# Experts of a routed feed-forward layer padded to 128 slots instead of 256, with rebuilt routing and one conversion on ScalarE

## The chip, the cores and the metric

One NeuronCore of a Trainium2 chip runs the whole program. The metric is the time of one execution on the device, in microseconds (us); smaller is better. The engines are named as in the profile: PE (TensorE, the matrix engine; PEld are its weight loads), DVE (VectorE), ACT (ScalarE), POOL (GpSimd, which here also issues the indexed DMAs) and SP (SyncE, which issues the plain DMAs).

## The reference

64 images become 64 x 37 = 2368 tokens of 192 numbers. After a patch embedding and an attention block comes a transformer block whose feed-forward part has 8 experts, of which each token uses the best two:

```python
def _moe_mlp(xn, gate_w, w1, b1, w2, b2):
    logits = xn @ gate_w                                   # (2368, 8)
    top_logits, top_idx = jax.lax.top_k(logits, TOP_K)     # 2 of 8
    top_gates = jax.nn.softmax(top_logits, axis=-1)
    gates = jnp.zeros((T, EXPERTS), xn.dtype).at[jnp.arange(T)[:, None], top_idx].set(top_gates)
    h = jax.nn.gelu(jnp.einsum('td,edh->teh', xn, w1) + b1, approximate=False)   # hidden width 768
    y = jnp.einsum('teh,ehd->ted', h, w2) + b2
    return jnp.einsum('ted,te->td', y, gates)
h = h + attention(layernorm(h))          # 12 heads of 16
x = x + _attention(_layer_norm(x, ...))  # second attention
return h + (x + _moe_mlp(_layer_norm(x, ...)))
```

So there are 2 x 2368 = 4736 pairs of a token and an expert.

## The kernel before

The program has three stages, written out by hand for each engine, with semaphores between them. The first two (embedding, then two attention layers over 22 tiles of 111 tokens) take the span up to about 430 us, and the change leaves them alone. It concerns the third.

**Routing.** With the logits of all tokens in SBUF, DVE finds the two best experts of every token (`find`, L912 to L918, 8 x 22 = 176 numbers a partition), PE counts tokens per expert with a triangular matrix (L567), and DVE turns the counts into a slot for each pair (L946 to L976). A slot belongs to an expert's region; each region is rounded up to whole tiles of `ST` = 256 slots. Nearly every one of these DVE operations is issued by `link`, which waits until it is finished before the next. Two one-hot tables in 16 bits are then built: which group of 128 slots a pair falls in (`where16`, 44 x 52 = 2288 numbers a partition, L989 to L995), and which place in that group (`slot16`, 44 tables of 128, L998). POOL multiplies the first with the gates (L1307, L1310) and DVE waits for it before it overwrites the table. PE multiplies the tables (L634, L642), so that DVE can write `row_of`, the row of the token that each slot holds (L1012), and `gate_of` (L1016). `etab` (L1004) holds the expert of each tile.

**Tiles.** `NS` = 26 tiles of 256 slots follow, each made of `SUB` = 2 halves of 128. The count is the worst case, (4736 + 8 x 255) / 256 rounded down, and all 26 are run whatever the routing. For tile s: POOL gathers its rows, one indexed DMA per half (`gather_x`, L1322, from `xrows` into `xs`); PE transposes them (`slot_t`, L585, 6 of 128 columns) and ACT copies the result to SBUF (`slot_ev`, L1185 and L1186); PE multiplies with the first weights (`slot_h`, L599, 6 chunks of 5 products of 256 columns); ACT applies the activation to 1536 numbers a partition (`hidden`, L1192, into `h32`); DVE splits that into a high half in 16 bits (L1022, into `hh`) and the rest (L1024, into `hl`), in `split_h`; PE multiplies both with the second weights (`slot_y`, L612, 36 products of 192 columns, and 2 for the bias at L617); DVE scales with the gate (`gate_y`, L1031, one operation per half); and POOL adds the rows into the output by one indexed DMA per half (`scatter_y`, L1333, into `out`).

What sets the order: PE runs, for each s, `slot_t(s + 1)`, `slot_h(s)`, `slot_y(s - 2)`. POOL runs `gather_x(s + 2)` and then `scatter_y(s - 3)`, in one queue. `h32` is a single buffer, so the activation of a tile waits for the split of the one before. A scatter waits until every scatter before it has landed, since rows are added to in memory:

```python
def scatter_y(s_):
    pool.wait_ge(y_ev, s_ + 1)
    if s_ >= 1:
        pool.wait_ge(y_out, 16 * SUB * s_)
```

`gate_y(s)` waits for the landing of scatter s - 2, since `yg` has two buffers. Steps 4 to 23 are a loop on PE; the rest is written out.

## Time and profile before

| | us |
|---|---|
| median of 3 runs | 669.48 (668.65 to 675.2) |
| profiled execution, its own time | 677.94 |
| its span (first to last instruction) | 676.0 |
| from the first operation of the routing (429.86) to the first product of tile 0 (475.91) | 46.05 |
| from there to the end of the span | 200.1 |
| PE busy | 587.1 (87%) |
| DVE busy | 383.3 (57%) |
| POOL busy | 345.9 (51%) |
| ACT busy | 238.5 (35%) |

Times inside the program are counted from the span's start. In a timeline, a row is: start in us, duration in us, engine, line of the kernel, operation, output<-inputs, shape, how many are merged into the row, and in brackets how long the engine was idle before it and what released it. PEclk is the clock that TensorE was granted, 1.00 being 2.4 GHz and 0.50 being 1.2 GHz. "issue" is time in which an engine waited for nothing that the profile shows.

### The profile page before, as it was taken

How to read it: one execution, taken by the hardware profiler on the slowest of the kernel's cores; microseconds unless marked ns; L12 is line 12 of the kernel's file. 1: busy time of each engine (PE TensorE's matmuls, PEld its weight loads, DVE VectorE, ACT ScalarE, POOL GpSimd, SP SyncE). 2: the span in 40 equal slices, each digit the busy share in tenths (PEclk: the TensorE clock that was granted, in tenths of full speed). 3: DMA queues.
4: the chain of work that ended last, by engine and by line, in shares of the span. 5: the costliest groups of instructions: out<-in, count | busy, mean ns of one | idle time of the engine just before them, and what ended most of it. 6: DMA issues, size and time to landing. Idle time of an engine off the chain costs nothing.

```text
span 676.0 us, 20207 instructions
## 1 busy us (share of the span) xinstructions
PE 587.1 (87%) x7240; PEld 514.2 (76%) x7241; DVE 383.3 (57%) x869; ACT 238.5 (35%) x501; POOL 345.9 (51%) x530
## 2 busy tenths in 40 slices
PE   5798999999999699999999996206899999999981
PEld 5798888778787488888888885105788889898870
DVE  2343368787887245767777763576345354444540
ACT  0001145545443216565656543100443333333310
POOL 1343036565655320444444546352568888888653
PEclk9899599999999659999999997556899999999996
DMA  5646001122120000213023102100133433433232
GB/s 166 235 161 184 11 1 48 47 81 59 47 81 14 1 1 3 63 34 83 12 81 93 40 13 69 42 0 18 53 43 56 57 58 53 62 54 58 41 36 24
DMA packets 30416, 38.64 MB, mean 57 GB/s; under 512 B 3970, under 2 KB 24939, under 8 KB 30378
## 3 DMA queue, kind: packets, MB, share of 16 engines
q1 hardware_dynamic: 20394, 27.90, 13.9%
q0 software_dynamic: 9984, 10.23, 10.3%
q8 instruction: 24, 0.39, 0.2%
q14 instruction: 14, 0.11, 0.1%
HBM read 29.06 MB, written 9.06 MB: 56 GB/s over the span
## 4 chain that ended last, share of the span: by engine, by line
PE 46%; DMA 15%; issue 12%; POOL 10%; DVE 9%; ACT 6%; SPq 1%; DVEq 1%; POOLq 0%; ACTq 0%
DMA out<-wqka,row_of 12%; PE psum L384 9%; POOL out L1333 7%; PE psum L403 6%; PE psum L352 5%; PE psum L441 5%; DVE mx L757 3%; PE psum L599 3%; PE psum L424 3%; DMA embbuf<-in_x 2%; PE psum L457 2%; PE psum L465 2%; ACT ptbuf L1106 2%; DVE wqka L1031 2%; PE psum L492 2%
## 5 line engine op out<-in xcount | busy, mean ns | idle before, releaser
L1224 POOL TENSOR_SCALAR vareps<-meanvar 111x1 f32<-111x1 f32 x88 | 32.1, 365 | 165.1 <-DVE meanvar L700 165.1
L1333 POOL DMA_INDIRECT out<-wqka,row_of x52 | 93.4, 1797 | 33.3 <-DVE wqka L1031 19.9
L1106 ACT ACTIVATE ptbuf<-psum 111x666 f32<-111x666 f32 x88 | 59.0, 723 | 104.1 <-PE psum L441 104.1
L757 DVE TENSOR_REDUCE mx<-psum 111x6 f32<-111x666 f32 x88 | 70.5, 842 | 21.3 <-PE psum L424 21.3
L1031 DVE TENSOR_SCALAR wqka<-psum,gate_of 128x192 f32<-128x192 f32 x52 | 19.4, 413 | 88.9 <-DMA out<-wqka,row_of 78.6
L599 PE MATMUL psum<-wqka,w1ah 128*128 128x256 f16 x312 | 60.4, 275 | 0.2 <-issue 0.2
L1192 ACT ACTIVATE qxbuf<-psum 128x1536 f32<-128x1536 f32 x26 | 37.7, 1452 | 61.8 <-PE psum L599 50.0
L352 PE MATMUL psum<-embbuf 128*111 128x192 f32 x264 | 48.4, 347 | 11.1 <-DMA embbuf<-in_x 10.9
L1228 POOL TENSOR_TENSOR rstd<-vareps,half 111x1 f32<-111x1 f32 (+1 forms) x88 | 52.8, 600 | 5.9 <-POOL vareps L1224 1.4
L352 PEld LDWEIGHTS psum<-embbuf 128*111 128x111 f32 x264 | 46.0, 189 | 12.8 <-issue 12.4
L612 PE MATMUL psum<-w2h,wqkb 128*128 x312 | 51.2, 246 | 0.0
L1185 ACT COPY wqka<-psum 128x768 f16<-128x768 f16 x26 | 20.8, 798 | 85.5 <-PE psum L585 85.5
L424 PE MATMUL psum<-ktbuf,qt 32*111 32x111 f32 x1056 | 41.8, 283 | 7.1 <-DVE ktbuf L746 3.5
L384 PE MATMUL psum<-xt_a,wqka 128*128 128x111 f32 x264 | 43.4, 304 | 3.2 <-ACT xt_b L1089 2.0
L424 PEld LDWEIGHTS psum<-ktbuf,qt 32*111 32x111 f32 x1056 | 34.7, 183 | 14.9 <-issue 12.0
L1243 POOL TENSOR_TENSOR h<-h,onorm 111x192 f32<-111x192 f32 x22 | 13.3, 604 | 60.9 <-DVE onorm L772 60.9
L599 PE MATMUL psum<-xl,w1bl 66*128 66x256 f16 x156 | 43.2, 277 | 0.0
L405 PE MATMUL psum<-xt_a,wqkb 64*128 64x111 f32 x264 | 43.2, 300 | 0.0
L403 PE MATMUL psum<-oall,wqkb 64*128 64x111 f32 x264 | 43.2, 300 | 0.0
L599 PE MATMUL psum<-wqka,w1bh 128*128 128x256 f16 x156 | 42.9, 275 | 0.0
L599 PE MATMUL psum<-wqka,w1al 128*128 128x256 f16 x156 | 42.8, 274 | 0.0
L384 PEld LDWEIGHTS psum<-xt_a,wqka 128*128 128x128 f32 x264 | 35.8, 205 | 8.4 <-issue 4.5
(186 smaller groups left out, 1517.3 us busy)
## 6 DMA issues: line engine op xcount, KB each, us to landing
embbuf<-in_x SPq DMA_DIRECT2D x11, 666.0 KB, 3.9
embbuf<-in_w SPq DMA_DIRECT2D x24, 192.0 KB, 3.9
embbuf<-in_w SPq DMA_DIRECT2D x8, 576.0 KB, 4.2
embbuf<-in_w SPq DMA_DIRECT2D x8, 384.0 KB, 3.4
xrows<-xall SPq DMA_DIRECT2D x10, 144.0 KB, 1.9
out<-h SPq DMA_DIRECT2D x2, 432.0 KB, 3.1
out<-wqka,row_of POOLq DMA_INDIRECT x52, 3.6
wqka<-in_wqk_a SPq DMA_DIRECT2D x1, 768.0 KB
```

The costliest lines, as they stand in the source:

```text
L352: last = nc.tensor.matmul(allbanks[6 + j % 2][0:TT, 0:DIM], patches[:, p, j, c, :], wemb[:, c, :], start=(c == 0), stop=(c == KC - 1))
L384: nc.tensor.matmul(ps[:, m * TT:(m + 1) * TT], wqka[:, l, c0:c0 + P], xx[:, p, :], start=(m == 0), stop=False, skip_group_check=True)
L403: nc.tensor.matmul(q_ps[:, m * TT:(m + 1) * TT], wqkb[D1:P, l, m * P:(m + 1) * P], xt_c[D1:P, p, :], start=False, stop=True, skip_group_ch ...
L405: last = nc.tensor.matmul(k_ps[:, m * TT:(m + 1) * TT], wqkb[0:D1, l, m * P:(m + 1) * P], xt_a[0:D1, p, :], start=False, stop=True, skip_g ...
L424: last = nc.tensor.matmul(s_ps[0:TT, i, m * TT:(m + 1) * TT], qt[r0:r0 + SLOT, p, m, :], kt[r0:r0 + SLOT, p, m, :], start=True, stop=True)
L599: last = nc.tensor.matmul(o, w[0:k, bass.ds(w1o + c * P, P)], xx, start=(n == 0), stop=(n == len(terms) - 1))
L612: nc.tensor.matmul(ps_y[:, j * DIM:(j + 1) * DIM], a[:, n:n + P], w[:, bass.ds(w2o + c * DIM, DIM)], start=(c == 0 and j == 0 and a is hh[ ...
L757: last = V.tensor_reduce(mx[:, :].rearrange("p (i c) -> p i c", c=SLOT)[:, i:i + 2, 0:MT], s_ps[0:TT, i:i + 2, 0:MT * TT].rearrange("p i ( ...
L1106: A.activation(pt[:, i:i + 2, :], s_ps[0:TT, i:i + 2, 0:MT * TT], ACT.Exp, scale=HD ** -0.5).then_inc(s["exp"], 1)
L1192: A.activation(h32, psum[:, 3 * p:3 * p + 3, :].rearrange("p b n -> p (b n)"), ACT.Gelu, scale=1.0 / (XS * W1S)).then_inc(gelu, 1)
L1228: pool.tensor_tensor(rstd[:, which, bass.ds(t, 1)], vareps[:, which, p:p + 1], half[:, :], ALU.pow).then_inc(rstd_in[which], 1)
L1333: pool.indirect_dma_start(out, bass.IndirectOffsetOnAxis(ap=row_of[:, a:a + 1], axis=0), yg[:, s_ % 2, j, :], None, bounds_check=last_row, ...
```

## The change

Expert regions are rounded up to 128 slots instead of 256. There are now 44 groups of 128 slots instead of 52 (`NA`), in 18 tiles of two halves (`PAIRS`) and 8 tiles of one half after them; `NS` is 26 as before. An expert's slots begin in whole tiles of two halves, and its last odd group lies in a tile of one. Every step of a tile takes `width(s)` halves. The tiles 16 and later are written out on every engine, for their number of halves is a constant there.

The high half of the activation is written by ACT instead of DVE, right behind the activation and ahead of `slot_ev`. The two table products with the gates move from POOL to DVE, behind `row_of`; the product with the partition number moves from DVE to ACT. The one-hot tables are built from 16-bit inputs, `slot16` by 4 operations of 11 x 128 numbers instead of 44 of 128. `etab` is computed behind the gate tables, from two comparisons instead of one. `find` has one operation less; most waits in the routing are put where a result is needed.

```diff
-NS = (2 * IMAGES * TOK + EXPERTS * (ST - 1)) // ST
+NA = (2 * IMAGES * TOK + EXPERTS * (P - 1)) // P
+PAIRS = (NA - EXPERTS) // SUB
+NS = PAIRS + NA - SUB * PAIRS
-NA = NS * SUB
+def width(s_):
+
+    return SUB if not isinstance(s_, int) or s_ < PAIRS else 1
...
-                for j in range(SUB):
+                for j in range(width(s_)):
...
-                    o = ps_h(p)[:, c * ST:(c + 1) * ST]
+                    o = ps_h(p)[:, c * ST:c * ST + n1]
...
-            with pe.Fori(4, NS - 3, 2) as s_:
+            with pe.Fori(4, PAIRS - 2, 2) as s_:
                 both(s_, 0)
                 both(s_ + 1, 1)
...
+            for s_ in range(PAIRS - 2, NS - 1):
+                both(s_, s_ % 2)
...
-                link(V.tensor_scalar(onehot, onehot, -float(EXPERTS), float(EXPERTS), ALU.mult, ALU.add))
-                link(V.tensor_tensor(onehot, onehot, rc("iota"), ALU.add))
-                link(V.tensor_reduce(gm[:, 3, :], onehot, AX, ALU.min))
-                link(V.tensor_tensor(onehot, rc("iota"), wide(gm[:, 3, :]), ALU.is_equal))
+                link(V.tensor_tensor(onehot, onehot, rc("order"), ALU.mult))
+                link(V.tensor_reduce(gm[:, 3, :], onehot, AX, ALU.max))
+                link(V.tensor_tensor(onehot, onehot, wide(gm[:, 3, :]), ALU.is_equal))
...
-            for n in range(NR):
-                V.tensor_scalar(slot16[n // NT][:, n % NT, :], iota16[:, :], place_in[:, n:n + 1], None,
+            for n in range(0, NR, NS16):
+                V.tensor_tensor(slot16[n // NT][:, n % NT:n % NT + NS16, :],
+                                iota16[:, :].rearrange("p (a b) -> p a b", a=1).to_broadcast([TT, NS16, P]),
+                                place_in[:, n:n + NS16].rearrange("p (n a) -> p n a", a=1).to_broadcast([TT, NS16, P]),
...
             def split_h(s_, p):
-                dve.wait_ge(gelu, s_ + 1)
-                if not isinstance(s_, int) or s_ >= 2:
-                    dve.wait_ge(y_done, s_ - 1)
-                V.tensor_copy(hh[p], h32).then_inc(hi_done, 1)
+                h1, high, low = (used(v, s_) for v in (h32, hh[p], hl[p]))
                 dve.wait_ge(hi_done, s_ + 1)
-                V.tensor_tensor(hl[p], h32, hh[p], ALU.subtract).then_inc(split, 1)
+                V.tensor_tensor(low, h1, high, ALU.subtract).then_inc(split, 1)
...
             def hidden(s_, p):
                 act.wait_ge(h_done, s_ + 1)
+                if isinstance(s_, int) and s_ == 0:
+                    act.wait_ge(gates_ready, 2)
...
+                act.wait_ge(gelu, s_ + 1)
+                if not isinstance(s_, int) or s_ >= 2:
+                    act.wait_ge(y_done, s_ - 1)
+                A.copy(used(hh[p], s_), used(h32, s_)).then_inc(hi_done, 1)
...
-                    pool.wait_ge(y_out, 16 * SUB * s_)
-                for j in range(SUB):
+                    pool.wait_ge(y_out, 16 * ahead(s_))
+                for j in range(width(s_)):
```

The order of DVE from the slot of each pair to `row_of`, before (embbuf and oall hold the one-hot tables, gm the slots, found and free are small):

```order
L985 TENSOR_SCALAR sub_of<-gm 111x44
L986 TENSOR_SCALAR sub_of<-sub_of 111x44
L987 SCALAR_TENSOR_TENSOR place_in<-sub_of,gm 111x44
L989 TENSOR_TENSOR embbuf<-wqkb,sub_of 111x2288
L992 TENSOR_SCALAR embbuf<-embbuf,wqkb 111x2288
L995 TENSOR_TENSOR embbuf<-embbuf,wqkb 111x2288
L998 TENSOR_SCALAR embbuf<-iota,place_in 111x128 x22
L998 TENSOR_SCALAR oall<-iota,place_in 111x128 x22
L1002 TENSOR_TENSOR wva<-wqkb,small 1x208
L1003 TENSOR_REDUCE etn<-wva 1x26
L1004 TENSOR_SCALAR etab<-etn 1x26
L1007 COPY found<-psum 128x104
```

The same place in the changed kernel:

```order
L1052 TENSOR_SCALAR ratio<-gm 111x44
L1053 TENSOR_SCALAR sub_of<-ratio 111x44
L1054 TENSOR_TENSOR qxbuf<-tables,sub_of 111x1936
L1056 SCALAR_TENSOR_TENSOR place_in<-sub_of,gm 111x44
L1059 TENSOR_TENSOR embbuf<-qxbuf,tables 111x1936
L1061 TENSOR_TENSOR embbuf<-tables,place_in 111x1408 x2
L1061 TENSOR_TENSOR oall<-tables,place_in 111x1408 x2
L1067 COPY found<-psum 128x88
```

The large operation at L992 is gone from DVE, 44 small ones have become 4, and `etab` (L1002 to L1004 before) has moved behind `row_of`.

The order of ACT in two written-out steps of the changed kernel, tile 17 (two halves) and tile 18 (one half), with the gather's copy of tiles 19 and 20 between (qxbuf on the left of ACTIVATE is `h32`, ptbuf and qxbuf on the left of CAST are `hh`):

```order
L1275 ACTIVATE qxbuf<-psum 128x1536
L1280 CAST ptbuf<-qxbuf 128x1536
L1266 COPY wqka<-psum 128x3x128
L1267 COPY xl<-psum 64x128
L1275 ACTIVATE qxbuf<-psum 128x6x128
L1280 CAST qxbuf<-qxbuf 128x6x128
L1266 COPY wqka<-psum 128x3x128
L1267 COPY xl<-psum 64x128
```

The CAST rows stood on DVE before (L1022). They are now between the activation and the copy of the next tile's rows.

POOL's queue at the change from two halves to one in the changed kernel (ptbuf and ktbuf receive gathers, out receives scatters):

```order
L1414 DMA out<-wqka,row_of 2698x192 x2
L1403 DMA ptbuf<-xrows,row_of 128x192
L1414 DMA out<-wqka,row_of 2698x192 x2
L1403 DMA ktbuf<-xrows,row_of 128x192
L1414 DMA out<-wqka,row_of 2698x192
L1403 DMA ptbuf<-xrows,row_of 128x192
L1414 DMA out<-wqka,row_of 2698x192
L1403 DMA ktbuf<-xrows,row_of 128x192
```

Before, every one of these rows was a pair (x2); the rows of scatters stay as many as the tiles.

## Rows read from the trace of the kernel before

**Rows 1.** The page, part 2: TensorE's granted clock in 40 equal slices.
```profile
PEclk9899599999999659999999997556899999999996
```

**Rows 2.** Busy time by stretch: in the tiles, and at the end.
```profile
576.00:604.00 28.00, 28.00 (x299) 25.03 (x298) 13.54 (x17) 10.09 (x13) 23.12 (x17) 1.00 0.39 57
650.00:676.00 26.00, 8.84 (x100) 7.69 (x97) 4.85 (x8) 0.58 (x1) 10.30 (x7) 0.76 0.27 28
```

**Rows 3.** Timeline of PE: transposes, first products, second products of one step.
```profile
480.90 0.50 PE L585 MATMUL psum<-identh,ptbuf 128*128 128x128 f16 x6
481.23 0.38 PE L599 MATMUL psum<-wqka,w1ah 128*128 128x256 f16 x2
...
484.53 0.50 PE L585 MATMUL psum<-identh,ktbuf 128*128 128x128 f16 x6
...
488.19 0.34 PE L612 MATMUL psum<-w2h,qxbuf 128*128 x2
...
491.53 0.51 PE L585 MATMUL psum<-identh,ptbuf 128*128 128x128 f16 x6
```

**Rows 4.** Timeline of POOL, DVE and ACT over one step in the loop.
```profile
576.84 2.07 POOL L1333 DMA_INDIRECT out<-wqka,row_of  x1 [0.30 <-DVE wqka L1031]
579.21 1.58 POOL L1333 DMA_INDIRECT out<-wqka,row_of  x1 [0.30 <-issue]
581.10 1.09 POOL L1322 DMA_INDIRECT ptbuf<-xrows,row_of  x1 [0.30 <-issue]
582.49 1.04 POOL L1322 DMA_INDIRECT ptbuf<-xrows,row_of  x1 [0.31 <-issue]
...
575.80 0.74 DVE L1031 TENSOR_SCALAR wqka<-psum,gate_of 128x192 f32<-128x192 f32 x2 [3.59 <-DMA out<-wqka,row_of]
576.46 0.95 DVE L1022 CAST qxbuf<-qxbuf 128x1536 f16<-128x1536 f32 x1
577.44 1.76 DVE L1024 TENSOR_TENSOR wqkb<-qxbuf 128x1536 f16<-128x1536 f32 x1
...
579.32 1.45 ACT L1192 ACTIVATE qxbuf<-psum 128x1536 f32<-128x1536 f32 x1 [2.24 <-PE psum L599]
583.00 0.80 ACT L1185 COPY wqka<-psum 128x768 f16<-128x768 f16 x1 [2.23 <-PE psum L585]
```

**Rows 5.** Timeline of POOL at the end: the last scatters.
```profile
661.79 1.55 POOL L1333 DMA_INDIRECT out<-wqka,row_of  x1 [0.30 <-issue]
666.08 1.55 POOL L1333 DMA_INDIRECT out<-wqka,row_of  x1 [2.74 <-DMA out<-wqka,row_of]
667.93 1.55 POOL L1333 DMA_INDIRECT out<-wqka,row_of  x1 [0.30 <-issue]
```

**Rows 6.** Timeline of DVE through the routing.
```profile
429.86 0.34 DVE L912 TENSOR_REDUCE gm<-qxbuf 111x22 f32<-111x176 f32 x1
...
438.32 0.34 DVE L946 COPY wqka<-psum 111x176 f32<-111x176 f32 x1 [0.18 <-PE psum L567]
...
444.41 0.19 DVE L985 TENSOR_SCALAR sub_of<-gm 111x44 f32<-111x44 f32 x1
...
456.25 2.54 DVE L995 TENSOR_TENSOR embbuf<-embbuf,wqkb 111x2288 f16<-111x2288 f16 x1 [3.92 <-POOL oall L1310]
458.70 3.66 DVE L998 TENSOR_SCALAR embbuf<-iota,place_in 111x128 f16<-111x128 f16 x22
...
467.50 0.21 DVE L1012 SCALAR_TENSOR_TENSOR row_of<-found,free 128x52 int32<-128x52 f32 x1
```

**Rows 7.** Timeline of PE from the gate product to the first tile.
```profile
467.97 1.74 PE L642 MATMUL psum<-oall 111*128 111x104 f16 x22
472.40 0.66 PE L585 MATMUL psum<-identh,ptbuf 128*128 128x128 f16 x6 [2.69 <-DMA ptbuf<-xrows,row_of]
474.92 0.82 PE L585 MATMUL psum<-identh,ktbuf 128*128 128x128 f16 x6 [1.86 <-DMA ktbuf<-xrows,row_of]
475.91 0.61 PE L599 MATMUL psum<-wqka,w1ah 128*128 128x256 f16 x2 [0.17 <-issue]
```

More of the change, by code:

```diff
@@ L55, with ahead, ahead_by_parity @@
 CHUNKS = ((0, 6), (6, 6), (12, 5), (17, NT - 17))
+def width(s_):
+    return SUB if not isinstance(s_, int) or s_ < PAIRS else 1
+def ahead(s_):
+    if isinstance(s_, int):
+        return SUB * min(s_, PAIRS) + max(s_ - PAIRS, 0)
+    return SUB * s_
+def ahead_by_parity(s_, p):
+    if isinstance(s_, int):
+        return sum(width(i) for i in range(p, s_, 2))
+    return s_ - p
 def inside(t, off):
@@ L943, in _ @@
-            tiles, before, through, start = (small[:, i, :] for i in range(4))
-            dve.wait_ge(ranked, 1)
-            flat = "p t e -> p (t e)"
-            link(V.tensor_copy(cnt[:, :, :].rearrange(flat), bank[1][0:TT, 0:NT * EXPERTS]))
-            for e in range(EXPERTS):
-                last = V.tensor_tensor_scan(place[:, :, e:e + 1].rearrange("p t a -> p (t a)"),
-                                            rc("ones").rearrange("p a t -> p (a t)"),
-                                            cnt[:, :, e:e + 1].rearrange("p t a -> p (t a)"), 0.0,
-                                            ALU.mult, ALU.add)
@@ L952, in _ @@
-            link(last)
+            parts, before, through = (small[:, i:i + 2, :] for i in (0, 2, 4))
+            start, limit, shift, step_to, single_to = (small[:, i, :] for i in range(6, 11))
+            base = small[:, 11, 0:1]
             def down(a, n):
@@ new lines, in _ @@
+            held = mark(V.tensor_tensor(filled, down(start, 2 * MAXT), rc("thr"), ALU.is_gt))
+            dve.wait_ge(gchain, counted)
+            for e in range(3):
+                prefix(e)
+            dve.wait_ge(gchain, held)
+            of_tiles = mark(V.tensor_reduce(parts.rearrange("p i e -> p e i"),
+                                            filled.rearrange("p e (i k) -> p e i k", i=2), AX, ALU.add))
+            for e in range(3, 5):
+                prefix(e)
+            dve.wait_ge(gchain, of_tiles)
@@ new lines, in _ @@
+            odd = mark(V.tensor_tensor(parts[:, 0, :], parts[:, 0, :], parts[:, 1, :], ALU.subtract))
+            for e in range(5, 7):
+                prefix(e)
+            dve.wait_ge(gchain, odd)
+            under = mark(V.tensor_tensor(
+                lower.rearrange("p (i e) f -> p i e f", i=2),
+                parts.rearrange("p i (a f) -> p i a f", a=1).to_broadcast([TT, 2, EXPERTS, EXPERTS]),
+                rc("tri8").rearrange("p (i e) f -> p i e f", i=1).to_broadcast([TT, 2, EXPERTS, EXPERTS]), ALU.mult))
@@ new lines, in _ @@
+            moved = mark(V.tensor_tensor(shift, shift, limit, ALU.subtract))
+            dve.wait_ge(gchain, begun)
+            over = mark(V.tensor_tensor(cnt[:, :, :], place[:, :, :], across(limit, TT, NT), ALU.is_ge))
+            dve.wait_ge(gchain, over)
+            link(V.tensor_tensor(cnt[:, :, :], cnt[:, :, :], across(shift, TT, NT), ALU.mult))
+            link(V.tensor_tensor(place[:, :, :], place[:, :, :], cnt[:, :, :], ALU.add))
+            chosen = [mark(V.tensor_tensor(one_hot[:, :, :], one_hot[:, :, :], place[:, :, :], ALU.mult))
+                      for one_hot in (first, second)]
@@ L1040, in _ @@
             split_h(3, 1)
[L1041 removed]
+            with dve.Fori(2, PAIRS - 3, 2) as s_:
                 for p in range(2):
@@ L1044, in _ @@
                     split_h(s_ + p + 2, p)
-            gate_y(NS - 2, 0)
-            gate_y(NS - 1, 1)
+            for s_ in range(PAIRS - 2, NS):
+                gate_y(s_, s_ % 2)
+                if s_ + 2 < NS:
+                    split_h(s_ + 2, s_ % 2)
         @block.scalar
@@ L1204, in _ @@
                     slot_ev(s_ + p + 2, p)
-            hidden(NS - 2, 0)
-            hidden(NS - 1, 1)
+            for s_ in range(PAIRS - 2, NS):
+                hidden(s_, s_ % 2)
+                if s_ + 2 < NS:
+                    slot_ev(s_ + 2, s_ % 2)
         @block.gpsimd
@@ L1319, in gather_x @@
                     pool.wait_ge(tt_done, s_ - 1)
-                for j in range(SUB):
-                    a = s_ * SUB + j
+                for j in range(width(s_)):
+                    a = ahead(s_) + j
                     pool.indirect_dma_start(xs[s_ % 2][:, j, :], None, xrows,
```

215 lines of the change are left out of this document (123 added, 92 removed).

## The prediction

> **What bounds the kernel now.** I read the clock and the busy shares first. The stage of the routing stands out in the strip of 40 slices [rows 1]: the granted clock falls to 0.5 to 0.7 around slice 27, for PE has almost nothing to do there. Then the busy time by stretch: in the tiles PE is busy for 28.0 of 28.0 us at the full clock, POOL for 23.1, DVE 13.5, ACT 10.1; in the last 26 us no engine is busy for half the time [rows 2]. So three parts have different limits.
>
> In the loop of tiles the timeline of PE gives a full step: 480.90 to 484.53 for transposes and first products, 488.19 to 491.53 for second products, 3.63 + 3.34 = 6.97 us [rows 3]. POOL is nearly as long: two scatter issues (2.07 and 1.58), two gather issues (1.09 and 1.04) and four pauses of 0.30 make 6.98 [rows 4]. ACT has a hole from 580.77 to 583.00 between the activation and the next copy [rows 4].
>
> At the end the scatters follow each other slowly: the second issue of tile 24 starts at 661.79, the first of tile 25 at 666.08, and POOL waited 2.74 us for the landing [rows 5]. A scatter that has to wait for the last issue before it therefore starts 4.29 us after that issue. From the last issue to the end of the span are 676.0 - 667.93 = 8.07 us.
>
> The routing is a chain on DVE from 429.86 to 467.50, where `row_of` is written, and then to the first product of tile 0 at 475.91 [rows 6, 7].
>
> **Routing, to the slots.** An operation on 176 numbers takes 0.34 us, 0.37 with its wait [rows 6]. Six of them go before the counts are asked of PE (two in `find`, three between the two calls, one of the validity). At 0.37 that would be 2.2; those with a constant are shorter, and I take 1.9. The gate arithmetic also leaves its place, but DVE waited 0.18 us for PE's counts behind it [rows 6], so it was covered and gives nothing. From the counts to the slots DVE took 438.32 to 444.41, 6.1 us; the new code has a few more operations, most on 8 or 16 numbers, and waits less. Bounds: as many full operations more as there are new ones of 176 numbers (four, +1.5), or the same list without its waits (-1.5). I take 6.5, +0.4. The slots are ready at 444.4 - 1.9 + 0.4 = 442.9.
>
> **Routing, the tables.** Before, from 444.41 to `row_of` at 467.50, 23.1 us. The large DVE row of 2288 numbers takes 2.54 us [rows 6], 1.11 ns a number, so 1936 numbers take 2.15 and 11 x 128 = 1408 take 1.56. New: two small operations 0.45, the hot table 2.1, the place 0.25, its product 2.1, four slot tables 6.2 (before 2 x 3.66 for 44 of them), PE's last 11 products 0.8 and its answer 0.1, three small operations 0.8. That is 12.8: `row_of` at 455.7, 11.8 earlier. What goes is mostly the product with the partition number, now on ACT and covered by the slot tables (about 2 us against 6.2), and the wait of 3.92 for POOL [rows 6].
>
> Part of it is given back. Before, the first product came 8.4 us after `row_of`, paced by gathers [rows 7]. Now DVE must do the gate arithmetic (1.2), two gate tables (4.3), and PE the gate products: 22 took 1.74 before at 104 columns [rows 7], so 44 at 88 columns take about 3.1. The first transposes come 0.2 + 1.2 + 4.3 + 3.1 = 8.8 after `row_of`; the second tile's wait for ACT's copy (1.9) and are followed by the first product 0.99 later, as 474.92 to 475.91 [rows 7]. In all 11.7 to 12: the first product at about 467.8, 8.1 earlier. `etab` (eight small operations, some 2.4 us) lies beside PE's gate products.
>
> A row of the Trainium skill speaks to the tables. The row of 2288 numbers has one 32-bit input and runs at 1.11 ns a number [rows 6]. "VectorE: DVE Perf Modes", section "Mode 2x_1P", says that with all operands in 16 bits and a step of one an operation on two tensors does two a cycle; the new tables are all 16 bits. "Vector Engine (DVE) Microarchitecture Reference", section 5.1, adds that one element read again and again was measured at one a cycle, which is the form here. No row of this case shows it; it is a rival below.
>
> **Full tiles.** PE's work does not change, 6.97. ACT gets the conversion: as many numbers as the activation, whose row is 1.45 [rows 4]; I take 1.45, bounds 0.95 (DVE's row) and 2.9 (twice). It waits for `slot_y(s - 2)`, which ends 3.34 after the activation's products. So from the end of the first products: conversion from 3.4 to 4.9, the copy of the next rows to 6.1, DVE's split 4.9 to 6.7, and the next activation can start at 6.97. It fits with 0.3 to spare, and an activation that is late by less than some microseconds delays nothing on PE, which needs it two steps on. Only in the first steps, where nothing is ahead, is `slot_ev(2)` late: the copy behind the first activation ends 1.45 later, while there was a hole of about 0.7; +0.7.
>
> The first scatter issue of a step took 2.07, the second 1.58; the first starts while DVE converts (576.46 to 577.41) [rows 4]. With the conversion on ACT I expect 1.58 for both, and POOL at 6.5. "SBUF — State Buffer" in the Trainium skill, section "Who interferes with whom", has the rule: a conversion of that kind on VectorE locks GpSimd out of a shared port, and ScalarE never does. By that rule the row's 0.5 us goes; it does not change the full step, since PE sets that.
>
> **Tiles of one half.** On PE 128 columns take 0.33 / 6 = 0.055 (the transposes, 480.90 to 481.23), 256 take 3.30 / 30 = 0.11 [rows 3]. A half tile is 3 x 0.055 + 30 x 0.055 + 19 x 0.083 + 0.2 = 3.6 us. But each is one scatter, which waits for the one before: 4.29 [rows 5]. So the scatters become the bound. Issue 1.58 + pause 0.30 + gather 1.04 + pause 0.30 = 3.2 on POOL fits in it.
>
> I count from the first scatter of tile 15. The one at 576.84 is of tile 12 [rows 4], so tile 15's is at 576.84 + 3 x 6.99 = 597.8, and before 676.0 - 597.8 = 78.2 us follow. After it PE's steps take 5.2 (half first products, full second) and then 3.6, so scatters are bound by landing: three gaps 15 to 18 of 1.88 + 4.29 = 6.17, seven gaps 18 to 25 of 4.29, then 8.07: 18.5 + 30.0 + 8.07 = 56.6. That is 21.6 less. PE must not fall behind: gather 23 is issued behind scatter 17, which holds PE about 2 us, less than the scatters lag.
>
> **Sum.** -8.1 + 0.7 - 21.6 = -29.0. Against the profiled execution: 677.94 - 29.0 = 648.9. That execution is 8.5 above the median of 669.48; the same difference from the median gives 640.5, the forecast.
>
> **Rivals.**
> - *Single scatters land sooner.* 4.29 is measured behind a pair, whose second may queue behind the first. For it: the gap has never been seen with one. Against: POOL's issue alone is 1.55 of it. If the step falls to PE's 3.6, 7 x 0.7 = 4.9 less: 635.6. Chance 0.15.
> - *16-bit tables at double rate*, by the rule above. Two tables, two gate tables and four slot tables take half: 4 x 1.05 + 4 x 0.73 = 7.1 less: 633.4. Chance 0.07.
> - *A half tile costs PE more than half.* The number of instructions is the same with half the columns, and register instructions lie between them. Lowest 3.6, highest the full 6.97; the middle, 5.3, is 1.0 above the scatters, 8 x 1.0: 648.5. Against: the transposes at 0.055. Chance 0.13.
> - *The clock falls.* PE is busy for 3.6 of 4.3 us in the half tiles. In the last stretch, with PE busy for 8.8 of 26 us, the granted clock was 0.76, in the routing 0.5 to 0.7 [rows 1, 2]. At 1.2 GHz a half tile takes 2 x 3.4 + 0.2 = 7.0, +2.7 on 7 steps: 659. "TensorE: Matmul & The Clock Gate" in the Trainium skill says idle time throttles the clock; this case's rows agree, with stretches in which PE stood idle for longer than it would here. Chance 0.05.
> - *Slower: instruction supply.* PE's steps 16 to 25 were mostly a loop and are now written out. If code arrives too slowly, each pays. It outweighs the gain from 29 / 10 = 2.9 us a step, that is steps of 7.2 in place of 4.3; at 8.0 the time is 640.5 + 37 = 677.5. Against: the written-out steps of tiles 2 and 3 before show no such hole in PE's timeline [rows 3]. Chance 0.02.
>
> **How the numbers follow.** The forecast keeps 0.58. About 1% is what a measurement of this kernel can tell from no change. Faster by over 1% is all but the last rival and a tail of the clock's: 0.97; within 1%: 0.01; slower: 0.02. The range, 630 to 654, takes in the first three rivals and the bounds of the routing (-1.9 to +1.1) and of the conversion, and leaves out the clock and the supply.
>
> **What would show it.** Right: first product of tile 0 near 468; full steps of 6.97 to 7.0; all scatter issues near 1.58; from tile 18 on scatters 4.3 apart with POOL waiting on landing; the span near 647. Wrong: large DVE tables of 1.1 us; single scatters 3.6 apart; products of 128 columns more than 0.07 apart; a clock under 1.00 before the last first products; full steps longer than 7.1.

## The result, and the profile after

The changed kernel takes 651.79 us (median of 4 runs, 646.98 to 652.09), the kernel before on the same chip 671.12: a ratio of 0.969, with a 95% interval of 0.962 to 0.976. That is 19.3 us less where 29.0 were forecast. The time lies in the range and the sign is right; a third of the gain is missing. In this section and the next, the medians are over all executions of a kernel and the ratios over those in the faster of the chip's two states alone.

The profiled execution took 651.55 us with a span of 649.8. The spans of the two profiles differ by more than the medians, 676.0 - 649.8 = 26.2, because the stage ahead of the routing, which the change does not touch, was 7.4 us shorter in this execution: the first operation of the routing starts at 422.50, and at 429.86 before [rows 6]. So all that follows is counted from the first operation of the routing: 246.1 us to the end of the span before, 227.3 after, 18.8 less.

The page of the changed kernel, part 2, the granted clock in 40 slices; then busy time by stretch: in the half tiles, and at the end (columns: length, PE, PEld, DVE, ACT, POOL busy, granted clock, DMA share, GB/s).
```profile
PEclk9899899999999659999999999555699999999987
```
```profile
604.00:616.00 12.00, 9.80 (x100) 7.08 (x99) 2.75 (x4) 4.35 (x8) 6.92 (x5) 1.00 0.25 44
629.00:649.80 20.80, 7.37 (x64) 5.62 (x63) 2.21 (x4) 1.64 (x2) 4.66 (x3) 0.75 0.17 19
```
The granted clock is 1.00 in the half tiles, as in the full tiles [rows 2], so they are not slow for want of clock. But PE is no longer busy all the time: 9.80 of 12 us, and no other engine is busier.

**The routing.** The timeline of DVE in the changed kernel.
```profile
422.50 0.34 DVE L942 TENSOR_REDUCE gm<-qxbuf 111x22 f32<-111x176 f32 x1
...
435.24 0.19 DVE L1052 TENSOR_SCALAR ratio<-gm 111x44 f32<-111x44 f32 x1
...
435.69 2.17 DVE L1054 TENSOR_TENSOR qxbuf<-tables,sub_of 111x1936 f16<-111x1936 f16 x1
...
440.10 3.15 DVE L1061 TENSOR_TENSOR embbuf<-tables,place_in 111x1408 f16<-111x1408 f16 x2
...
448.17 0.20 DVE L1072 SCALAR_TENSOR_TENSOR row_of<-found,free 128x44 int32<-128x44 f32 x1
```
From the first operation to the first one that uses the slots (L1052; before, L985 in [rows 6]) it is 12.7 us (forecast 13.0), and to `row_of` 25.7 (25.8). PE's timeline closes the stage.
```profile
459.11 0.80 PE L614 MATMUL psum<-identh,ktbuf 128*128 128x128 f16 x6 [1.24 <-ACT xl L1267]
460.13 0.60 PE L629 MATMUL psum<-wqka,w1ah 128*128 128x256 f16 x2 [0.22 <-issue]
```
The first product comes 460.13 - 422.50 = 37.6 us after the first operation, 46.05 before: 8.4 less, where 8.1 were forecast. A table of 1936 numbers in 16 bits takes 2.17 us, 1.12 ns a number, no faster than the one with a 32-bit input at 1.11 [rows 6].

**The full tiles.** The timeline of ACT in the last of them.
```profile
565.82 1.45 ACT L1275 ACTIVATE qxbuf<-psum 128x1536 f32<-128x1536 f32 x1 [1.31 <-PE psum L629]
569.11 1.47 ACT L1280 CAST ptbuf<-qxbuf 128x1536 f16<-128x1536 f32 x1 [1.84 <-PE psum L647]
...
572.79 1.45 ACT L1275 ACTIVATE qxbuf<-psum 128x1536 f32<-128x1536 f32 x1 [1.25 <-PE psum L629]
```
The period is 572.79 - 565.82 = 6.97 us, and ACT even waits 1.25 us for PE: the conversion of 1.47 (forecast 1.45) fits. One step of the loop takes 7.15, as one of 7.11 did before. In the first three steps the activations follow each other at 4.91, 4.84 and 5.96 us, before at 4.40, 4.34 and 5.55: 1.4 us lost, where I had 0.7. There the activations of tiles 1 and 2 wait for DVE's split, and the split waits for a conversion that is 1.47 long in place of 0.95 [rows 4], so each of these steps pays about half a microsecond, and not the first alone.

**The half tiles.** This is where most of the missing gain is, 9.1 of 10.2 us. The chain of waits over two of them (start, us, what):
```profile
604.80 0.66 issue
605.46 1.73 PE psum L642 x18
607.18 0.18 PE psum L647
607.37 0.27 PE psum L614 x3
607.64 0.36 issue
608.00 3.04 PE psum L629 x30
611.03 0.70 issue
611.73 1.66 PE psum L642 x18
```
From one set of second products to the next it is 611.73 - 605.46 = 6.27 us, not 3.6. There are two holes in it in which PE waits for no other engine, only for its own instructions ("issue"): 0.36 ahead of the first products, 0.70 ahead of the second. And 30 first products take 3.04 us, 0.10 each, where 128 columns were to take 0.055. PE's timeline shows how.
```profile
608.55 0.28 PE L629 MATMUL psum<-wqka,w1ah 128*128 128x128 f16 x2
608.67 0.22 PE L629 MATMUL psum<-wqka,w1al 128*128 128x128 f16 x1
608.77 0.22 PE L629 MATMUL psum<-wqka,w1bh 128*128 128x128 f16 x1
608.89 0.22 PE L629 MATMUL psum<-xl,w1bl 66*128 66x128 f16 x1
609.01 0.28 PE L629 MATMUL psum<-wqka,w1ah 128*128 128x128 f16 x2
```
A group of five products takes 609.01 - 608.55 = 0.46 us; the two to `w1ah`, between which nothing stands, are 0.06 apart and the others 0.11. Where the gap is 0.11, the code of `slot_h` has an instruction that computes the address of the next weights in a register; the profile does not list such instructions, so this is a reading of the code, which e1 and e12 below test. In a full tile the 256 columns take 0.11 [rows 3], as long as this gap.

**The end.** POOL's timeline of the changed kernel, the last six scatters.
```profile
614.31 1.58 POOL L1414 DMA_INDIRECT out<-wqka,row_of  x1 [1.50 <-DVE wqka L1106]
620.64 1.55 POOL L1414 DMA_INDIRECT out<-wqka,row_of  x1 [4.75 <-DVE wqka L1106]
626.78 1.55 POOL L1414 DMA_INDIRECT out<-wqka,row_of  x1 [4.58 <-DVE wqka L1106]
634.02 1.55 POOL L1414 DMA_INDIRECT out<-wqka,row_of  x1 [5.69 <-DVE wqka L1106]
638.27 1.55 POOL L1414 DMA_INDIRECT out<-wqka,row_of  x1 [2.70 <-DMA out<-wqka,row_of]
642.56 1.55 POOL L1414 DMA_INDIRECT out<-wqka,row_of  x1 [2.73 <-DMA out<-wqka,row_of]
```
The last two gaps are 4.25 and 4.29 and end with a landing, just as behind a pair [rows 5]. But three gaps ahead of them are 6.1 to 7.2 and end with DVE's result, that is with PE: the scatters are not the bound there. From the first scatter of tile 15, at 584.07, it is 65.7 us to the end, where I had 56.6 and the kernel before 78.2. By the forecast's own terms, the three gaps from tile 15 to 18 take 20.5 us (18.5), the seven from 18 to 25 take 38.0 (30.0), and the way from the last issue to the end 7.2 (8.07).

So the parts add up: routing -8.4; +0.8 from the first product to the first activation (6.01 us at a granted clock of 0.57, 5.18 at 0.66 before, and 4.87 at 0.71 for the same changed kernel in e11_after_again below, so it is no effect of the change); +1.2 from there to the scatter of tile 15, by the three first steps; -12.5 behind it. In all -18.8, by the numbers before rounding.

### The profile page after: what moved, and what is told of

It is laid out like the page before. It is cut to its first block, busy times and chain, and to the rows that moved or that the text cites. A ratio compares the mean times of both kernels' runs of the same rounds, so it can differ in the third digit from the quotient of the medians.

```text
span 649.8 us, 19704 instructions
## 1 busy us (share of the span) xinstructions
PE 561.2 (86%) x7064; PEld 486.9 (75%) x7065; DVE 349.3 (54%) x804; ACT 262.7 (40%) x528; POOL 308.9 (48%) x512
## 4 chain that ended last, share of the span: by engine, by line
PE 68%; DVE 10%; issue 8%; ACT 6%; DMA 4%; POOL 1%; SPq 1%; DVEq 0%; POOLq 0%; ACTq 0%
PE psum L629 12%; PE psum L642 10%; PE psum L413 9%; PE psum L432 6%; PE psum L381 6%; PE psum L470 5%; DVE mx L787 3%; DMA embbuf<-in_x 3%; PE psum L453 2%; PE psum L486 2%; ACT ptbuf L1183 2%; PE psum L494 2%; PE psum L521 2%; PE psum L441 2%; PE psum L614 2%
## 5 line engine op out<-in xcount | busy, mean ns | idle before, releaser
L1414 POOL DMA_INDIRECT out<-wqka,row_of x44 | 71.5, 1624 | 54.7 <-DVE wqka L1106 38.6
L1106 DVE TENSOR_SCALAR wqka<-psum,gate_of 128x192 f32<-128x192 f32 x44 | 16.7, 414 | 97.5 <-PE psum L647 97.5
L629 PE MATMUL psum<-wqka,w1ah 128*128 128x256 f16 (+1 forms) x312 | 56.0, 261 | 2.8 <-issue 2.7
L1275 ACT ACTIVATE qxbuf<-psum 128x1536 f32<-128x1536 f32 (+1 forms) x26 | 32.6, 1254 | 40.6 <-PE psum L629 37.3
L642 PE MATMUL psum<-w2h,wqkb 128*128 x264 | 47.8, 248 | 0.0
L413 PE MATMUL psum<-xt_a,wqka 128*128 128x111 f32 x264 | 42.0, 297 | 3.3 <-ACT xt_b L1166 2.0
L1403 POOL DMA_INDIRECT ptbuf<-xrows,row_of x22 | 24.6, 1120 | 39.1 <-DVE row_of L1072 27.4
L629 PE MATMUL psum<-xl,w1bl 66*128 66x256 f16 (+1 forms) x156 | 40.7, 261 | 0.0
L629 PE MATMUL psum<-wqka,w1al 128*128 128x256 f16 (+1 forms) x156 | 40.6, 260 | 0.0
L629 PE MATMUL psum<-wqka,w1bh 128*128 128x256 f16 (+1 forms) x156 | 40.6, 260 | 0.0
```

The source lines that it names most:

```text
L413: nc.tensor.matmul(ps[:, m * TT:(m + 1) * TT], wqka[:, l, c0:c0 + P], xx[:, p, :], start=(m == 0), stop=False, skip_group_check=True)
L629: last = nc.tensor.matmul(o, w[0:k, bass.ds(w1o + c * P, P)], xx, start=(n == 0), stop=(n == len(terms) - 1))
L642: nc.tensor.matmul(ps_y[:, j * DIM:(j + 1) * DIM], a[:, n:n + P], w[:, bass.ds(w2o + c * DIM, DIM)], start=(c == 0 and j == 0 and a is hh[ ...
L1275: A.activation(used(h32, s_), used(psum[:, 3 * p:3 * p + 3, :].rearrange("p b n -> p (b n)"), s_), ACT.Gelu, scale=1.0 / (XS * W1S)).then_ ...
L1414: pool.indirect_dma_start(out, bass.IndirectOffsetOnAxis(ap=row_of[:, a:a + 1], axis=0), yg[:, s_ % 2, j, :], None, bounds_check=last_row, ...
```

## The experiments

Theory A, formed on the trace above, is this: in a half tile PE is limited by its stream of instructions (loads of the expert's number from `etab` into a register, and register instructions ahead of each product with another weight), which a full tile's columns cover. The main rivals: scatters, code supply, the conversion on ACT. Ratios are to the kernel before on the same chip, with the 95% interval. The half tiles are tiles 18 to 25, and a step is the distance between two activations on ACT.

**e1_fixed and e2_fixed_load.** The half tiles take a fixed expert (their output is then computed with other experts' weights), without and with the loads.
```diff
 def h_step(s_, p):
+    if isinstance(s_, int) and s_ >= PAIRS:
+        return slot_h(s_, p, s_ % EXPERTS * HID)
     slot_h(s_, p, pe.snap(expert(s_) * HID))
```
That is e1, and `y_step` in the same way; in e2 the `pe.snap(expert(s_) * ...)`, which load the expert's number and multiply it, are made for these tiles too, and not used.


> The changed kernel, but the eight tiles of one half use an expert fixed in the program (tile number mod 8) in place of the one read from etab, so PE has neither the loads of etab nor a register instruction between the products of these tiles; the output is that of other experts for them. In the changed kernel the activations of tiles 20 to 24 start 6.25 us apart. Theory A (the loads and register instructions starve PE in tiles of one half): the products fall to 0.055 us apart, PE could do a tile in 3.6, the scatters set 4.3 us a tile, and the span shrinks by 7 x 1.95 + some 3 at the end, 14 to 17 us. Theory B (the code of the written-out steps arrives too slowly): there are still as many products, so the step stays near 6 us, at most 1 us less for the instructions that go, and the span shrinks by less than 7. A gap between single scatters of 3.6 or less would say that my 4.29 was wrong.

> As e1_fixed, but the loads of etab and the multiplications behind them stay, with their results unused, so that only the register instructions between the products are gone; the same part of the output is of other experts. Theory A says how its cost divides: the hole ahead of the second products (0.66 to 0.70 us) and that ahead of the first (0.37) stay if the load makes them, and the six chunks of first products fall from 0.46 to 0.275 us each. Then a tile is 3.6 + 0.9 = 4.5 us on PE and the span is 12 to 15 us under that of the changed kernel. Theory B: as the changed kernel, within 3 us.

Measured: e1 648.26 us, 0.961 (0.958 to 0.965); e2 643.50 us, 0.961 (0.958 to 0.964); by the ratios the two are equal. PE's timeline of e1 in a half tile:
```profile
592.29 0.28 PE L629 MATMUL psum<-wqka,w1ah 128*128 128x128 f16 x2
592.40 0.22 PE L629 MATMUL psum<-wqka,w1al 128*128 128x128 f16 x1
592.46 0.22 PE L629 MATMUL psum<-wqka,w1bh 128*128 128x128 f16 x1
592.51 0.22 PE L629 MATMUL psum<-xl,w1bl 66*128 66x128 f16 x1
592.57 0.28 PE L629 MATMUL psum<-wqka,w1ah 128*128 128x128 f16 x2
```
Five products take 0.28 us, all 0.055 apart, and where nothing else is late a step is 3.65 to 3.8 us, in e1 and in e2. So my 3.6 us was right for the columns, and what was missing is the stream. In e2 the scatters now come 4.23 to 4.32 us apart (610.35, 614.63, 618.92, 623.17, 627.49, 631.72), as forecast, and from tile 15's scatter to the end it is 58.2 us (forecast 56.6). What is left over is one gap: from the scatter of tile 18 to that of 19 it is 6.27 us (5.2 to 6.3 in every run with half tiles), and no run explains it. The loads that stay in e2 make a hole of 0.41 ahead of the first products and none ahead of the second: a load costs its time only where the stream has not run ahead of the products. Theory A had a step of 4.5 for e2, so it put too much on the loads. The totals expected were too large as well, 14 to 17 us and 12 to 15: the whole excess of the half tiles over the forecast was 9.1, and e2 gets 7.5 of it back. That e1, with fewer instructions, is not faster than e2 has another cause, below under the hardware.

A next limit shows in e2:
```profile
594.40 0.27 PE L629 MATMUL psum<-wqka,w1ah 128*128 128x128 f16 x2 [0.41 <-issue]
...
600.03 0.34 PE L614 MATMUL psum<-identh,ktbuf 128*128 128x128 f16 x3 [2.10 <-DMA ktbuf<-xrows,row_of]
```
PE waits 2.10 us for a gather, because POOL issues that gather only at 597.39, behind a pair of scatters of which the first, at 593.65, had waited 1.63 us for a landing.

**e3_preload.** The experts of the eight half tiles are loaded into registers ahead of tile 0. The address instructions stay.
```diff
...
 pe.wait_ge(routed, 1)
+for s_ in range(PAIRS, NS):
+    e = expert(s_)
+    held[s_] = [pe.snap(e * HID), pe.snap(e * (HC * DIM)), pe.snap(e * DIM)]
 slot_t(0, 0)
```
In the lines left out, `h_step` and `y_step` of these tiles take `held[s_]`.


> The changed kernel with the experts of the eight tiles of one half loaded into registers once, before the first tile, and kept; nothing of the output changes. The register instructions between products stay. Theory A: the holes of 0.66 and 0.37 us go, the chunks stay at 0.46, a step is about 5.2 instead of 6.25: 8 x 1.0 = 8 us less, paid back by eight loads before the first tile, 0.3 to 0.7 each, 2.4 to 5.6, as far as these aren't covered by the gathers: net 2 to 6 us less. Theory B: the step stays at 6.25 and the span grows by 0 to 5.

Measured: 653.17 us, 0.974 (0.971 to 0.978). The step falls from 6.25 to 4.9 (4.91, 4.89, 4.90; two others, at 5.88 and 6.09, are longer), 1.35 for two loads, and from the first activation to the end it is 175.9 us in place of 183.7. But PE's timeline shows what was paid:
```profile
465.33 0.82 PE L614 MATMUL psum<-identh,ptbuf 128*128 128x128 f16 x6 [4.28 <-issue]
```
Eight loads take 4.28 us in a place where PE has nothing else to do and all wait for it, 0.54 each. The mechanism is as theory A had it, but the 2 to 6 us that it expected to gain did not come.

**e4_written_out.** The loop over tiles 4 to 15 is written out on PE.
```diff
-with pe.Fori(4, PAIRS - 2, 2) as s_:
-    both(s_, 0)
-    both(s_ + 1, 1)
+for s_ in range(4, PAIRS - 2):
+    both(s_, s_ % 2)
```


> The changed kernel with PE's loop over tiles 4 to 15 written out as well; nothing is computed in another way. Theory A: full tiles have enough columns to cover their register instructions, so the steps stay 6.97 to 7.0 us and the time is within 1 us. Theory B: if code of written-out steps arrives too slowly, at 6.2 us a single step of 104 products and loads and 148 in a full one, the full steps grow to 8 or 9 us, and the span by 12 to 25 us.

Measured: 651.75 us, 0.971 (0.967 to 0.975); the full steps stay at 6.97 to 6.98 but for three of 7.04 to 7.20 (the changed kernel has one of 7.15), and the half ones at 6.2 to 6.3. Code that is written out costs next to nothing here (0.2 us over these steps together); the rival of the code supply falls.

**e5_all_pairs.** The new routing and conversion with 26 tiles of two halves.
```diff
-NA = (2 * IMAGES * TOK + EXPERTS * (P - 1)) // P
-PAIRS = (NA - EXPERTS) // SUB
+NA = 2 * ((2 * IMAGES * TOK + EXPERTS * (ST - 1)) // ST)
+PAIRS = NA // SUB
...
```
The line left out adapts a table of constants to whole tiles.


> Edit: the changed kernel with 26 tiles of two halves and no tile of one half (52 slots of 128 instead of 44); the rebuilt routing and ScalarE's conversion stay. It parts the routing from the padding. Theory A (the sum's terms: routing worth 8 us, conversion -0.7 to nothing, the rest of the gain from the half tiles): 7 us under the kernel before, ratio 0.987 to 0.992, so 10 to 14 us over the changed kernel; the last scatters again in pairs, one pair per 8 us or so. Rival (the gain of 19 us lies mainly in the routing and the conversion, and half tiles bring little): ratio near 0.972.

Measured: 665.91 us, 0.990 (0.985 to 0.994). The half tiles, with 44 groups of slots in place of 52, carry 2% and the routing with the conversion 1%, as theory A has it. The last scatters come in pairs again, but a pair every 6.1 to 6.5 us, not every 8.

**e6_dve_high.** The high half is converted by VectorE again.
```diff
 def split_h(s_, p):
+    dve.wait_ge(gelu, s_ + 1)
+    if not isinstance(s_, int) or s_ >= 2:
+        dve.wait_ge(y_done, s_ - 1)
+    V.tensor_copy(high, h1).then_inc(hi_done, 1)
...
```
The lines left out take the copy off ScalarE.


> Edit: the changed kernel with the activation's high half converted by VectorE again. Theory A: no more than 1 us either way against the changed kernel (ratio 0.967 to 0.973 against before), since the loop's period of 6.98 us is TensorE's; a first scatter of a tile is issued in about 2.07 us again in place of 1.60. Rival (the longer way ACT takes, 1.47 us of conversion in place of VectorE's, sits on the wait for the split in the half tiles and makes them long): half tiles 0.5 us or more shorter, 4 us or more gained in all.

Measured: 647.66 us, 0.967 (0.956 to 0.977). The first steps are 4.40, 4.33 and 5.54 again (1.4 us gained, a little more than the 1 us that I allowed), the half tiles stay at 6.25, and a first scatter issue takes 2.04. The rival falls. From the first activation to the end it is 181.2 us against 182.6 in e11_after_again: in the profiles the conversion on ScalarE buys nothing and costs those 1.4 us. The ratios are too wide to tell so small a difference.

**e7_spread.** The eight loads of e3 stand behind the first products of tiles 2, 3, 16 and 17, two at a time.
```diff
 h_step(s_, p)
+if isinstance(s_, int) and s_ in (2, 3, 16, 17):
+    for k in range(2):
+        n = PAIRS + 2 * (2, 3, 16, 17).index(s_) + k
+        e = expert(n)
+        held[n] = [pe.snap(e * HID), pe.snap(e * (HC * DIM)), pe.snap(e * DIM)]
 y_step(s_ - 2, p)
...
```


> Edit: as e3_preload, but the experts of the eight half tiles are loaded two at a time after the first products of tiles 2, 3, 16 and 17, not all ahead of tile 0. Theory A (the loads cost what TensorE's instruction stream takes where nothing hides them, and 30 full products queued hide them): the half tiles keep e3's 4.9 us to 5.5 us, and the 4 to 5 us that e3 paid ahead of tile 0 go away but for 1 to 2: ratio 0.961 to 0.968, 3 to 6 us under the changed kernel, the best with the right output so far. Rival (a load is not hidden behind queued products, it stalls about 0.6 us each wherever it stands): 5 us come back in these four tiles, ratio 0.974 as e3.

Measured: 648.51 us, 0.965 (0.956 to 0.975). The ratio fits both sides, but the steps do not: here theory A, as I had put it, fell and its rival stood. The steps around these four places grow from 5.96, 6.98, 6.81 and 6.65 to 7.27, 8.24, 7.81 and 7.69, 4.6 us in all, 0.58 a load. PE's timeline of e7 in tile 3:
```profile
483.37 0.34 PE L642 MATMUL psum<-w2h,ptbuf 128*128 x2 [1.09 <-issue]
```
A full tile of the loop has no such hole, so its own two loads are covered, but two more are not. I infer that the stream of a full tile is nearly as long as its 6.97 us of columns. That would also give the half tile's 6.25: with 19 products and 3 transposes less but the same loads and address instructions, its stream is hardly shorter.

**e8_one_load.** One load per half tile, kept in registers from the first to the second products.
```diff
 def h_step(s_, p):
+    e = expert(s_)
+    w1o = pe.snap(e * HID)
+    if isinstance(s_, int) and s_ >= PAIRS:
+        held[s_] = [pe.snap(e * (HC * DIM)), pe.snap(e * DIM)]
...
```


> Edit: the changed kernel with one load of the expert's number per half tile (kept in registers from its first products to its second) in place of two. Theory A with the cost spread evenly over both loads: half of e3's gain in the tiles, a half tile of 5.7 us in place of 6.25, 3 to 4 us under the changed kernel, ratio 0.963 to 0.967. Rival (only the load ahead of the first products costs anything, or only the one ahead of the second, the hole of 0.7 us): with the second removed, 5.5 us per tile if the hole of 0.7 us is its own, and 6.25 us if it was not.

Measured: 648.65 us, 0.964 (0.955 to 0.972). The step is 5.51 to 5.61 (5.7 expected), so the load was 0.70 of 6.25, the size of its hole. Since the two loads of e3 were worth 1.35, the other one is worth 0.65, nearly the same. From the first activation to the end it is 178.9 us, 3.8 under e11_after_again, as theory A expected.

**e9_two_early, e10_best, e11_after_again, e12_fixed_first**, side by side on one chip.
```diff
+def hold(n):
+    e = expert(n)
+    held[n] = [pe.snap(e * HID), pe.snap(e * (HC * DIM)), pe.snap(e * DIM)]
...
 for s_ in range(2):
+    if s_ == 0:
+        for n in range(PAIRS, PAIRS + 2):
+            hold(n)
     slot_t(s_ + 1, 1 - s_)
```
This is e9, in which the other six half tiles call `hold` ahead of their first products. e10 is e9 with the edit of e6. e12 is the changed kernel with `s_ % EXPERTS * HID` as the first products' weight offset in half tiles, the loads kept.

> Edit: one load of the expert's number per half tile as in e8_one_load, and those of the first two half tiles stand between the transposes of tile 0 and of tile 1, where TensorE waits 1.24 us for ScalarE in the changed kernel. Theory A (a load costs about 0.6 us wherever TensorE does not wait for something else, e7 and e3; nothing where it waits): two half tiles at 4.9 us, six at 5.55 us, the start of tile 0 not later by more than 0.2 us: 6 to 7 us under the changed kernel, 1 to 2 us under e8_one_load. Rival (the two loads cost their 1.1 us there too): equal to e8_one_load.

> Edit: e9_two_early with the high half converted by VectorE, as in e6_dve_high, where the steps of the first three tiles took 4.40, 4.33 and 5.54 us in place of 4.91, 4.84 and 5.96. Theory A: the two gains add, 1.4 us under e9_two_early, 8 to 9 us under the changed kernel (ratio near 0.958 to before), the best version with the right output. Rival (VectorE becomes late in half tiles of 4.9 us and the gain goes): equal to e9_two_early.

> No edit: the changed kernel once more, beside the two above and the next, so that they are compared on one chip. Its ratio to before should again be 0.965 to 0.973.

> Edit: in the half tiles only the first products address the weights of a fixed expert, so that the 24 register instructions between them go; both loads stay, and the second products keep their 13 register instructions. The kernel leaves out the choice of expert in the first layer of these tiles. Theory A (five products with four register instructions take 0.46 us in place of the 0.275 us of their columns, six times): the half tile falls by about 1.1 us to 5.1 us, 8 to 9 us gained over eight tiles until scatters bind. Rival (the cost is the loads' alone, register instructions are free): a half tile stays at 6.2 us.

Measured: e9 645.84 us, 0.961 (0.955 to 0.967); e10 643.91, 0.959 (0.953 to 0.965); e11 649.99, 0.967 (0.961 to 0.973); e12 646.36, 0.960 (0.953 to 0.966). PE's timeline of e9 at the new place:
```profile
461.21 0.85 PE L614 MATMUL psum<-identh,ptbuf 128*128 128x128 f16 x6
463.30 0.80 PE L614 MATMUL psum<-identh,ktbuf 128*128 128x128 f16 x6 [1.24 <-ACT xl L1282]
```
The transposes of tile 1 still wait 1.24 us for ACT, to the same hundredth, though two loads now stand ahead of them: a load is free where PE waits for another engine. The first step between half tiles (18 to 19) is then 4.74 in place of 5.73 in e11; the next is no shorter (6.56), for it still holds tile 17's own load, with its hole of 0.70. The load spared ahead of tile 18 gives nothing, because that activation waits for DVE's split: the step from 17 to 18 is 6.65 in e1, e3, e9 and e11 alike. In all e9 is 4.8 us under e11 from the first activation to the end (6 to 7 expected), e10 6.3 us (8 to 9 expected), so both fell short. e10 is the best version with the right output: 6 us of median under the changed kernel beside it, 0.9%, and the profile says the same. The intervals of their two ratios still overlap a little, and those of e8, e9 and e10 almost wholly, so the order of these three rests on the profiles.

e12 takes 24 register instructions out of the half tile: steps of 5.24, 5.21 and 5.34, so 1.0 us for 24, about 0.04 each on average. Its rival, that register instructions are free, falls. The gain in time, 3.6 us of median, is less than the 8 to 9 that I wrote, because the scatters are late here: that of tile 15 comes 2.8 us later than in e11, behind which the step gains 4.5 (next table, and the last section).

The table is from the traces. It has the bare step (between half tiles, where nothing else was late), the time from the first activation to tile 15's first scatter, and the time from there to the end of the span.

| kernel | bare step, us | to the scatter, us | to the end, us |
|---|---|---|---|
| before | 6.97 (full) | 116.7 | 78.2 |
| e5 | 6.98 (full) | 119.6 | 78.6 |
| changed kernel | 6.25 | 117.9 | 65.7 |
| e11 (the same) | 6.25 | 117.9 | 64.7 |
| e4 | 6.25 | 119.4 | 63.7 |
| e6 | 6.25 | 116.5 | 64.7 |
| e8 | 5.55 | 118.0 | 60.9 |
| e9 | 5.55 | 118.0 | 59.8 |
| e10 | 5.55 | 116.5 | 59.8 |
| e3 | 4.9 | 118.0 | 57.9 |
| e7 | 4.9 | 122.5 | 57.9 |
| e12 | 5.2 | 120.7 | 60.2 |
| e1 | 3.65 | 119.9 | 58.6 |
| e2 | 3.8 | 117.9 | 58.2 |

Under a step of about 4.9 the last column no longer falls: there the scatters' 4.28 us bind, and the forecast's 56.6 is nearly reached. That is the bound that the prediction had put first, and it comes second.

## Why the prediction was right or wrong

- **Routing**: right, -8.4 for -8.1, and at each stop: slots, `row_of`, first product. The rival of tables at double rate falls: 2.17 us for 1936 numbers in 16 bits, 3.15 for a pair of slot tables. The Trainium skill has both sides: "VectorE: DVE Perf Modes", section "Mode 2x_1P", gives 16-bit operands with a step of one two results a cycle, and "Vector Engine (DVE) Microarchitecture Reference", section 5.1, has one element read again and again by such an operation at one a cycle. The trace agrees with the second.
- **Full tiles and conversion**: right in the loop, 6.97 to 7.0 (but for one step of 7.15) with ACT waiting for PE. The ramp was mis-sized, +1.4 for +0.7: I charged the copy behind the conversion once, and not that the longer conversion stands in the chain of each of the first three tiles (e6 gives the 1.4 back).
- **Half tiles**: the step that failed is "A half tile is 3 x 0.055 + 30 x 0.055 + 19 x 0.083 + 0.2 = 3.6 us. But each is one scatter [...] So the scatters become the bound." The columns do take 3.65 (e1), but the step takes 6.25, by the stream of instructions: without the two loads it is 4.9 (e3), and without the address instructions as well 3.65, so 1.35 and 1.25 in this order; 24 of the address instructions are worth 1.0 (e12). In the other order the shares differ: with the address instructions gone and the loads kept the step is 3.8 (e2), so the loads alone cost only 0.15. The two costs are not independent, and only their sum of 2.6 is firm. The sum on record had no term for either: PE was taken for an engine whose time goes by columns alone. Behind tile 15's scatter this made 65.7 in place of 56.6.
- **The rival "A half tile costs PE more than half"** had the mechanism, and even named the register instructions, at a chance of 0.13. Its size, 5.3, was a middle with no row behind it. One of the record's signs of being wrong, products of 128 columns more than 0.07 apart, also came true, at 0.10. I had read the transposes at 0.055 as evidence against it, but in the code no register instruction stands between transposes, so they could not show it. Among the rivals this should have had the largest chance: PE's rows told the columns only, and the code has four address computations to five products.
- **Single scatters**: the gap is 4.25 to 4.29 where the landing binds (4.13 to 4.35 over all runs), so this rival falls; only the way from the last issue to the end is shorter, 7.2 (7.2 to 7.5 over all runs) in place of 8.07 behind a pair.
- **The clock** stayed at 1.00 through the half tiles with PE busy for 9.80 of 12 us; **code supply** cost nothing (e4).

## What to carry to other kernels

Before cutting a product's columns, list the instructions between the products on that engine's queue, loads and address computations too: when the columns are halved and the instructions are not, the instructions become the bound. Here a load into a register was free where the engine waited for another or where its stream was ahead, and cost 0.54 to 0.70 us elsewhere, also in a tile that looks full of work; keep one value in registers rather than loading it twice. And read a row as evidence only for a form that has the same instructions around it.

## What the runs showed of the hardware

A scatter issue takes longer not only when VectorE converts, but also when it subtracts. With the conversion on ScalarE a first issue took 1.62 us (1.58 forecast) and with it on VectorE 2.0 to 2.1, which fits the rule quoted in the prediction. But e1 has no conversion on VectorE, and there POOL's and DVE's timelines show this:
```profile
504.60 3.11 POOL L1418 DMA_INDIRECT out<-wqka,row_of  x1 [1.19 <-DVE wqka L1110]
...
512.64 2.18 POOL L1418 DMA_INDIRECT out<-wqka,row_of  x1 [0.30 <-issue]
...
519.75 2.10 POOL L1418 DMA_INDIRECT out<-wqka,row_of  x1 [0.30 <-issue]
```
```profile
504.45 1.76 DVE L1103 TENSOR_TENSOR wqkb<-qxbuf,ptbuf 128x1536 f16<-128x1536 f32 x1 [0.61 <-ACT ptbuf L1284]
...
511.56 1.76 DVE L1103 TENSOR_TENSOR wqkb<-qxbuf 128x1536 f16<-128x1536 f32 x1 [0.54 <-ACT qxbuf L1284]
...
518.60 1.76 DVE L1103 TENSOR_TENSOR wqkb<-qxbuf,ptbuf 128x1536 f16<-128x1536 f32 x1 [0.61 <-ACT ptbuf L1284]
```
The splits end at 506.21, 513.32 and 520.36, and the issues at 507.71, 514.82 and 521.85: in each case 1.49 to 1.50 later, as the issue at 576.84 before ends 1.50 after the conversion that ended at 577.41 [rows 4]. In all the profiles here, 155 scatter issues start while a long operation of VectorE runs (at least 0.2 us before its end), 56 in conversions and 99 in subtractions. Of these, 153 end 1.42 to 1.51 us after that operation, and the 16 gather issues of this kind end 0.87 to 0.96 after it. The two others start within 0.01 us of the operation's own start and take the usual 1.58. So it is the start that counts: an issue that is first is not held, and one that comes second is.

The rule in the Trainium skill's "SBUF — State Buffer" ("Who interferes with whom") speaks of a port shared between the two engines. It has operations on two tensors contend with GpSimd's reads alone, and reports the delay of a DMA for copies and not for them. These rows agree for the conversion and differ for the subtraction, which is an operation on two tensors and delays the issue as well; the measurement decides.

This has a price that I had not expected. With the conversion gone from VectorE, its split starts 0.5 to 0.6 us after the gate's result and, in the changed kernel, 0.3 us behind the scatter's start; in e1 it starts 0.15 us ahead of it. Such a scatter takes 3.1 us, POOL is late, and in e1, e5 and e12 each later first scatter of a tile meets the split until near the loop's end: 2.1 + 1.59 + 1.09 + 1.03 + 4 x 0.30 = 7.01 us, as long as the period, so POOL does not catch up. The profiles of these three show it from the scatter of tile 3 on (3.11, 2.99 and 3.08 us), and not the changed kernel's two profiles. Tile 15's scatter then comes 1.7 to 2.8 us later (e1 119.9, e5 119.6, e12 120.7, against 117.9), and e1, which leaves out the loads that e2 keeps, has nothing to show for it. In e4 the same scatter takes 2.74 us, but the next first scatter starts only behind the split, at 1.62, and the lag is 1.4 us.

What makes the scatter of tile 3 slip can be read in part from the traces, here in e4 and in e3:
```profile
502.28 2.74 POOL L1413 DMA_INDIRECT out<-wqka,row_of  x1 [1.55 <-DMA out<-wqka,row_of]
```
```profile
508.70 1.62 POOL L1421 DMA_INDIRECT out<-wqka,row_of  x1 [1.04 <-DVE wqka L1113]
```
In e4, as in e5, the scatter waits for the landing of the one before, not for the gate. It starts 5.88 and 5.63 us after the last issue (5.51 and 5.53 in e1 and e12) in place of 5.03 in the changed kernel, where it starts 0.29 behind the gate's result. In e3 it is also late, 5.35, but still 0.01 us ahead of the split at 508.71, and takes its usual 1.62. So a landing that is half a microsecond late is enough to turn the order round. Why it is late in one execution and not in another is open; no run was made on it.
